# Two heads' query products alternate between two bands of output rows

**Trace summary.** The page is one execution under the profiler, slowest core; times in us unless marked ns, Lnnn a source line. Parts: engine busy times, 40 slices in busy tenths (PEclk is TensorE's granted clock), DMA queues, the critical chain, the costliest instruction groups (busy, mean ns, idle before and its releaser), DMA issues. The chain is left out here.

```text
span 4806.9 us, 65239 instructions
## 1 busy us (share of the span) xinstructions
PE 3445.5 (72%) x17517; PEld 2481.8 (52%) x17518; DVE 2348.9 (49%) x4019; ACT 1564.0 (33%) x3561; POOL 1647.3 (34%) x1605
## 2 busy tenths in 40 slices
PE   5877777779997879999957566666545666642893
PEld 2466656338885657777736444444443444431562
DVE  3587777863442212222159855555474333342333
ACT  1344444113332212222227444444202343421231
POOL 1277777000000100000000177777205777744003
PEclk9999999889998989999975588888756777765996
DMA  3366666110002000000014333333163333343113
GB/s 111 131 186 183 179 182 180 56 30 7 11 0 75 0 1 1 1 0 0 0 51 151 106 92 91 91 88 89 58 210 99 94 94 94 92 141 122 56 57 102
DMA packets 196345, 397.95 MB, mean 83 GB/s; under 512 B 35865, under 2 KB 96520, under 8 KB 196232
## 3 DMA queue, kind: packets, MB, share of 16 engines
q0 software_dynamic: 83840, 248.54, 18.0%
q1 hardware_dynamic: 112424, 148.40, 9.5%
HBM read 348.42 MB, written 48.79 MB: 83 GB/s over the span
## 5 line engine op out<-in xcount | busy, mean ns | idle before, releaser
L498 POOL DMA_INDIRECT sums_rows<-z_table,sums_index x896 | 948.2, 1058 | 308.3 <-issue 262.2
L557 PE MATMUL sums_p_sum<-sums_weighted,sums_hot 128*128 128x260 f32 (+1 forms) x1792 | 610.2, 500 | 474.9 <-DVE sums_weighted L2123 429.1
L557 PEld LDWEIGHTS sums_p_sum<-sums_weighted,sums_hot 128*128 128x128 f32 x1792 | 431.5, 250 | 640.4 <-issue 537.0
L2123 DVE TENSOR_TENSOR sums_weighted<-sums_rows,second_odds 128x1024 f32<-128x1024 f32 x224 | 274.5, 1225 | 501.3 <-DMA sums_rows<-z_table,sums_index 349.0
L498 POOL DMA_INDIRECT attend_first_rows<-kv_table,attend_first_index x448 | 466.1, 1040 | 153.9 <-issue 130.9
L546 PE MATMUL attend_first_p_look<-first_node,attend_first_hotT 128*128 x904 | 240.0, 412 | 146.3 <-DVE attend_first_product L656 145.8
L510 ACT ACTIVATE sums_distance<-kept_lane,edges_rel 128x128 f32<-128x128 f32 x904 | 288.4, 389 | 2.6 <-PEq L123 1.7
L546 PEld LDWEIGHTS attend_first_p_look<-first_node,attend_first_hotT 128*128 128x128 f32 x904 | 173.1, 201 | 209.8 <-issue 188.2
L1361 ACT ACTIVATE experts_act<-experts_pW,experts_offset,experts_scale 128x640 f32<-128x640 f32 x160 | 141.4, 884 | 409.2 <-PE experts_pW L1408 409.2
L2010 PE MATMUL odds_banks<-odds_es_parts,odds_hots 128*128 128x100 bf16 (+1 forms) x2688 | 187.6, 234 | 119.4 <-DVE odds_hots L1858 63.8
L1323 DVE SCALAR_TENSOR_TENSOR experts_y<-experts_pS,experts_gate,experts_y 128x256 f32<-128x256 f32 x200 | 96.8, 484 | 347.9 <-PE experts_pS L1432 347.9
(11 more groups left out here) (413 smaller groups left out, 6181.9 us busy)
## 6 DMA issues: line engine op xcount, KB each, us to landing
odds_cast<-rows_dram SPq DMA_DIRECT2D x224, 256.0 KB, 3.5
sums_rows<-z_table,sums_index POOLq DMA_INDIRECT x896, 2.8
mix_qkv<-project_first_outs SPq DMA_DIRECT2D x25, 384.0 KB, 2.5
slots<-route_zeros SPq DMA_DIRECT2D x60, 128.0 KB, 1.7
slot_experts_rows<-slots SPq DMA_DIRECT2D x60, 128.0 KB
results<-slot_experts_y SPq DMA_DIRECT2D x58, 128.0 KB
attend_first_rows<-kv_table,attend_first_index POOLq DMA_INDIRECT x448, 3.7
kv_table<-project_first_outs SPq DMA_DIRECT2D x25, 256.0 KB, 2.0
```

Source lines behind the costliest of these rows:

```text
L498: pool.indirect_dma_start(t.rows[:, u, m, :], None, table, bass.IndirectOffsetOnAxis(ap=t.index[:, half, at:at + 1], axis=0)).then_inc(s.r ...
L557: ins = pe.matmul(t.p_sum[:, u % 2 * BP + m, 0:width], t.hot[:, u % DEEP, c, :], t.weighted[:, u % 2, c, 0:width], start=n == 0, stop=n == ...
L2123: dv.tensor_tensor(t.weighted[:, u % 2, :, 0:C].rearrange("p m (h d) -> p m h d", h=H), t.rows[:, u, :, :].rearrange("p m (h d) -> p m h d ...
```

**Timings so far.**

| what | before |
| --- | --- |
| median of three runs | 4797.75 us |
| the profiled execution: its own time, its span | 4808.65 us, 4806.9 us |
| mean granted TensorE clock | 0.836 of full speed |
| TensorE matmul, weight load: share of the span | 72%, 52% |
| VectorE, ScalarE, GpSimd: share of the span | 49%, 33%, 34% |
| products of queries: first and last start | 1056.9 us, 1470.6 us |

**Reference program.**

```python
qn = _normalize(q) * (scale * temperature)
kn = _normalize(k) * scale
vN = v1 / N                       # v1 is a column of ones beside v: 33 columns
kv_mod = jnp.einsum('bhni,bhnj,bhne->bhije', kn, kn, vN)
kv = jnp.einsum('bhnd,bhne->bhde', kn, vN)
vsum = jnp.sum(vN, axis=-2)[:, :, None, :]
y = A * jnp.einsum('bhni,bhnj,bhije->bhne', qn, qn, kv_mod) \
    + scale ** 2 * Bc * jnp.einsum('bhnd,bhde->bhne', qn, kv) + scale ** 4 * Cc * vsum
y_norm, y = (y[..., :1], y[..., 1:])
y = y / y_norm
out = jnp.transpose(y, (0, 2, 1, 3)).reshape(B, N, H * D)
return out @ Wproj.T + bproj
```

**Modification.** The products of two heads are issued together: for each of the five pieces the product of the even head (rows 0 to 32), then that of the odd head (rows 64 to 96). A pair's products come after the turning step of the head two behind it, so a tile now begins with six turning steps, and its last two pairs follow each other. `headT` has four buffers instead of three, and ScalarE's wait for a free one goes by pairs.

```diff
-        headT = sb("headT", [P, 3, 4, P])
+        headT = sb("headT", [P, 4, 4, P])
...
-                                after(ac, head_done, n * H0 + max(c - 4, 0))
-                                ac.copy(headT[:, (c - 2) % 3, :, :], pT[c % 2][:, :, :]).then_inc(kept, 1)
+                                after(ac, head_done, n * H0 + max((c - 2) // 2 * 2 - 2, 0))
+                                ac.copy(headT[:, (c - 2) % 4, :, :], pT[c % 2][:, :, :]).then_inc(kept, 1)
...
-                        for c in range(QUADS + 1):
+                        for c in range(QUADS + 2):
...
-                            if c >= 3:
-                                h = c - 3
-                                pe.wait_ge(kept, n * QUADS + c)
-                                if h == 0:
+                            if c >= 5 and c % 2 == 1:
+                                pair = (c - 5, c - 4)
+                                pe.wait_ge(kept, n * QUADS + c - 1)
+                                if c == 5:
                                     after(pe, heads_kept, n - BEHIND[j] + 1)
-                                to = pH[j % 2][h % 2 * 64:h % 2 * 64 + VW, h // 2, :]
-                                pe.matmul(to, k.mixed[0:FLAST, FCH - 1, h * VW:(h + 1) * VW], restT[0:FLAST, h, :],
-                                          start=True, stop=False)
-                                for m in range(4):
-                                    ins = pe.matmul(to, k.mixed[:, m, h * VW:(h + 1) * VW], headT[:, h % 3, m, :],
-                                                    start=False, stop=m == 3)
-                                ins.then_inc(head_done, 1)
+                                for m in range(5):
+                                    for h in pair:
+                                        to = pH[j % 2][h % 2 * 64:h % 2 * 64 + VW, h // 2, :]
+                                        if m == 0:
+                                            ins = pe.matmul(to, k.mixed[0:FLAST, FCH - 1, h * VW:(h + 1) * VW], restT[0:FLAST, h, :],
+                                                            start=True, stop=False)
+                                        else:
+                                            ins = pe.matmul(to, k.mixed[:, m - 1, h * VW:(h + 1) * VW], headT[:, h % 4, m - 1, :],
+                                                            start=False, stop=m == 4)
+                                ins.then_inc(head_done, 2)
```

**Predicted.** TensorE was taken to bound the stage; per tile 4.0 us saved by overlap and 1.5 by fewer turns, against 0.5 to 1.5 of waits, net 4.0, over 25 tiles 100 us: 4699 us, range 4672 to 4742.

**Outcome.** The edit saved 2.4% of the run time.

The kernel after takes 4682.03 us (median of four runs, 4676.19 to 4688.28) against 4801.2 us before (median of four runs as well); the ratio is 0.9755, 95% interval 0.9736 to 0.9774. The profiled execution took 4688.28 us, its span is 4686.5 us.

The account below looks back on a forecast made before the run.

Parts of the forecast that it names:

- TensorE bounds the stage, so what it saves comes off the end: Stage of 414 us, 25 tiles of 16.6 us: TensorE sets its pace, and barriers pass the gain on to the end.
- Two heads run at once: Products of two heads on different output rows overlap: a tile's 80 matmul records fall from 8.8 to 4.8 us, 4.0 saved.
- Four turns fewer between transposes and products: Three turns between transposes and products in a tile instead of seven; four turns of 0.37 us save 1.5 us.
- The six turning steps at a tile's opening: Six turning steps without products between them, two buffers and 0.59 us copies make TensorE wait 0.5 to 1.5 us a tile.
- The way to a slower kernel: 36 changes of output rows a tile each empty the array for 0.17 us: 125 us more, 4923 us; slower had chance 0.02.
- Without overlap only 10 to 25 us would be saved: Case where the paired heads' products in the stage simply do not overlap: some 10 to 25 us saved.

**Why the prediction was right, and where it was off.**

The main cause of the measured 119 us (4801.2 to 4682.03 us, ratio 0.9755) is that products of two heads that write to different output rows, 0 to 32 and 64 to 96, run at once on TensorE when they are issued in alternation. With the odd heads moved to the even heads' rows, in a second bank, and order, turns and waits left as in the kernel after, the kernel took 4795.31 us, 113 us more: the twenty weight loads of a pair of heads, which stand for its ten products, went from 1.02 to 2.11 us. With the rows left and the alternation alone undone, it took 4742.95 us, 61 us more.

The forecast was 4699 us. Its steps in turn:

- *TensorE bounds the stage, so what it saves comes off the end.* This held. The stretch of the query products went from 413.7 to 296.3 us, 117.4 us of the 119 us, or 115.9 us counted from the first turning step, 4.64 us a tile; what follows it took 3340.4 us after and 3336.3 us before. VectorE and ScalarE are busy for 154.83 and 156.45 us of the new stretch of 296.6 us, so they still fit.
- *Two heads run at once, as they do in the stage ahead, where the keys' heads alternate between the same rows.* This held, and to the full. A tile's products took 7.95 us before (six heads of 1.02 us, and the last two, which were adjacent and already overlapped somewhat, in 1.83 us) and 4.21 us after (two pairs of 1.02 us and the last two in 2.17 us): 3.7 us saved. The estimate was 4.0 us, from 8.8 to 4.8; both ends of it were 0.6 to 0.9 us too high, and that the difference came out near is luck. It took the 0.11 us that one load lasts for the pace, where ten loads of a head take 1.02 us. The Trainium skill, page TensorEngine Tiling (Array Packing), section Key Properties, states that different tiles of the array can load weights and multiply in parallel; this case's trace agrees, with twenty loads in the 1.02 us that ten had taken.
- *Four turns fewer between transposes and products save 1.5 us a tile.* The gaps are as forecast, 0.17 us going to products and 0.20 us going back, three pairs of them instead of seven. With two turns put back into each tile the kernel took 4700.97 us against 4682.03 us; its stage grew by 12.9 us, 0.26 us a turn and not 0.37: a pair's loads in two parts span 0.94 us instead of 1.02, so part of a gap is made up for beside it. The same section of the Trainium skill states that a change of tiling mode drains the engine; the trace agrees in that the gap stands at every change between 128 output rows and 33, and at no change of band within a pair; that the gap is a drain no run shows.
- *The six turning steps at a tile's opening make TensorE wait 0.5 to 1.5 us.* This is the term that was mis-sized. The sum took it at its upper end (4.0 + 1.5 - 1.5 = 4.0 us a tile); it measured 0.45 us, one wait for ScalarE's copy before the sixth step, 10.8 us in 24 tiles. The fifth step fits behind the fourth with no wait. With the measured terms the sum is 3.74 + 1.48 - 0.45 = 4.77 us a tile, and a tile gave 4.64. The rest, 0.13 us, no run took apart; a part of it lies in the transposes, of which two steps in a row take 0.86 us against twice 0.42.
- *The way to a slower kernel: each change of output rows empties the array.* It did not happen. A pair changes rows nine times and shows no gap. The sum for it, 125 us more, counted 1.1 us a tile as saved, where the forecast's own terms (1.5 us less a wait of 0.5 to 1.5) leave 0 to 1.0.
- *Without overlap only 10 to 25 us would be saved.* With both heads on the same rows the kernel was 8.8 us faster than before (4795.31 against 4804.08 us, ratio 0.9983, 0.9971 to 0.9996), just below that.

**What to carry to other kernels.**

Where products fill only a small band of output rows (33 here), put a second set of them on another band and issue the two in alternation; here that, with four turns fewer a tile, took a stage bound by TensorE from 413.7 to 296.3 us, and moving both sets to the same rows lost 107.6 of the 117.4 us again. Look first in the same kernel for a stage that already alternates: the pace of its matmuls prices the change before it is made (here four of 512 columns in 0.98 us, where 0.11 us for 128 columns would make 1.76). Count as well how often TensorE goes back and forth between wide transposes and such products, since each such turn cost 0.26 us here, and what the new order makes it wait for: 0.45 us a tile for copies here, where 1.5 us had been assumed.

**What the runs showed of the hardware that was not expected.**

With a pair's heads one after the other, the odd head's first matmul started at 1202.61 us, ahead of the even head's last three, which by their place in the program come first and which started from 1202.71 us on. So in this run the engine started a matmul ahead of three that come before it and write to other rows, but did not reach over a whole head's ten: that order took 1.70 us for a pair, alternation 1.02 us. In the kernel before, a tile's last two heads, adjacent on different rows, overlapped already (1.83 us instead of 2.04).

On the same rows a pair of alternating heads took 2.11 us, slightly more than twice the 1.02 us of one head alone. Both are spans of weight loads; by the trace, which models the ends of matmuls, a block's last matmul ends 0.27 us after its last load (1260.80 and 1260.53 us in the kernel before), so a block split by a turn looks a little cheaper than its pace of 0.11 us a record. That fits the 0.26 us that a turn cost net where its gaps add up to 0.37 us, but no run took the two apart.
